# Projecting the third attention's keys inside the first routed layer, and gathering its rows further ahead

### What is the reference?

```python
def routed_layer_1(x, gate_w, w1, w2, w3):          # L1_ffn: top 2 of 8 experts, no capacity
    scores = softmax(x2d @ gate_w.T); top_scores, sel = top_k(scores, 2)
    order = argsort(sel.reshape(-1), stable=True); token = order // 2
    xr = x2d[token] * top_scores_sorted[:, None]
    for e in range(8):
        h = silu(xe @ w1[e]) * (xe @ w3[e]); out += h @ w2[e]
    return zeros.at[token].add(out)

def cross_attention_2(x, context, Wq, Wk, Wv, Wo, bo):   # 8 heads of 64 channels, 64 keys
    q, k, v = heads(x @ Wq), heads(context @ Wk), heads(context @ Wv)
    attn = softmax(einsum('bhnd,bhmd->bhnm', q, k) * 64 ** -0.5)
    return merge(einsum('bhnm,bhmd->bhnd', attn, v)) @ Wo + bo

x = x + L0_xattn(layernorm(x), ctx) ; x = x + L0_ffn(layernorm(x))
x = x + L1_xattn(ctx, layernorm(x)) ; x = x + routed_layer_1(layernorm(x))
x = x + cross_attention_2(layernorm(x), ctx)
x = x + L2_ffn(layernorm(x))                         # top 2 of 8 experts, 1024 rows each
x = x + L3_xattn(layernorm(x), ctx) ; x = x + L3_ffn(layernorm(x))
```

### What does the change do?

- The key projection (`a2_wk`) leaves the attention's `project`, with its ScalarE copy and the load of the context pair. It is done for all 16 pairs in the first routed layer: 6 of the 32 half pairs ahead of the counts of the last group, 26 behind them. Each half pair is two matmul calls of 256 columns into one of three PSUM banks and one ScalarE copy of 512 columns.
- The keys of pairs 0 to 7 stay in SBUF (the tile KV). Those of pairs 8 to 15 are stored to DRAM, 512 KB a pair, and loaded again in the attention. The loads of the context pairs and these stores stand on SyncE's queue ahead of the loads of the expert rows.
- GpSimd issues the gathers of three tiles ahead of the pipeline and then alternately one and two tiles a step.

```diff
+AHEAD = NT // 2
+KEPT = AHEAD // 2
+FILLS = 2 * AHEAD
+FILLED = (0, 0, 0, 0, 0, 6)
@@ attention2_mixture_stage
-        cK = sb("cK", [P, 2, 2, P])
+        kept = net.KV[:, :, :].rearrange("p (i a) n -> p i (a n)", a=NT // KEPT).rearrange("p i (j t) -> p i j t", j=4)
-        pQ, pK, pV, pT = [ps(n, [P, 512]) for n in ("pQ", "pK", "pV", "pT")]
+        pQ, pX, pV, pT = [ps(n, [P, 512]) for n in ("pQ", "pX", "pV", "pT")]
+            for p in range(2):
+                sp.wait_ge(net.s_keys[p], 16 * ((AHEAD - KEPT) // 2))
             def load_keys(i, p):
-                free(sp, s_k, i, per=2)
-                sp.dma_start(cK[:, p], pairs[i]).then_inc(s_cK[p], 16)
+                if i >= KEPT:
+                    if i >= KEPT + 2:
+                        sp.wait_ge(s_S, 2 * i - 2)
+                    sp.dma_start(k[:, p].rearrange("p j t -> p (j t)"), net.dram["keys_ahead"][i - KEPT]
+                                 ).then_inc(s_k[p], 16)
...
+            def gather(u):
+                if u >= IN_FLIGHT:
+                    combine.arrive(pool, u - IN_FLIGHT)
+                combine.gather(u)
+
+            def gather_ahead(u, p):
+                lo = min(3 + u + u // 2, NT)
+                for t in range(lo, min(4 + u + (u + 1) // 2, NT)):
+                    gather(t)
+
+            for t in range(3):
+                gather(t)
             pipeline(pool, NT, [(3, lambda u, p: ln.pool_rstd(pool, u, p)),
-                                (0, lambda u, p: combine.gather(u)),
+                                (1, gather_ahead),
...
-                                (5, take_half(k, pK, s_k, s_ks)), (13, when_pair(apply))):
+                                (13, when_pair(apply))):
...
             def project(i, a):
                 pair = i // 2
-                landed(pe, s_cK, pair, pair % 2)
-                free(pe, s_ks, i, bufs=1)
-                for j in range(2):
-                    at = P * (2 * a + j)
-                    m = nc.tensor.matmul(pK[:, 2 * P * j:2 * P * j + 2 * P], w("a2_wk", at, at + P),
-                                         cK[:, pair % 2].rearrange("p a t -> p (a t)"), start=True, stop=True)
-                m.then_inc(s_k, 1)
                 pe.wait_ge(s_xts, i + 3)
...
             def scores(u, p):
                 done(pe, s_qs, u // 2 * 2 + 1)
-                done(pe, s_ks, u // 2 * 2 + 1)
+                i = u // 2
+                if i >= KEPT:
+                    landed(pe, s_k, i - KEPT, (i - KEPT) % 2)
+                keys = k[:, i % 2] if i >= KEPT else kept[:, i]
@@ mixture_stage (first routed layer)
+        pA = [pX, H[:, 4], H[:, 5]]
+            def load_context(i, p):
+                free(sp, s_made, i, per=2)
+                sp.dma_start(cT[:, p], pairs[i]).then_inc(s_cT[p], 16)
+
+            def send(i, p):
+                if i >= KEPT:
+                    done(sp, s_taken, i, per=2)
+                    sp.dma_start(net.dram["keys_ahead"][i - KEPT], keys[:, p]).then_inc(net.s_keys[p], 16)
+
+            pipeline(sp, AHEAD, [(0, load_context), (1, send)], straight=True)
             pipeline(sp, n, [(3, load_down), (0, load_rows), (1, load_up)])
...
+            def take_keys(lo, hi):
+                for f in range(lo, hi):
+                    i, half = divmod(f, 2)
+                    cols = slice(512 * half, 512 * half + 512)
+                    done(act, s_made, f)
+                    if half == 0 and i >= KEPT + 2:
+                        act.wait_ge(net.s_keys[i % 2], 16 * ((i - KEPT) // 2))
+                    nc.scalar.activation(kept[:, i, cols] if i < KEPT else keys[:, i % 2, cols], pA[f % 3][:, 0:512],
+                                         ACT.Copy).then_inc(s_taken, 1)
...
                 if g + 1 < len(GROUPS):
                     take_gt(g + 1)
+                take_keys(FILLED[g], FILLED[g + 1])
                 act.wait_ge(s_arg, g + 1)
...
+            take_keys(FILLED[-1], FILLS)
...
+            def project_keys(lo, hi):
+                for f in range(lo, hi):
+                    i, half = divmod(f, 2)
+                    if half == 0:
+                        landed(pe, s_cT, i, i % 2)
+                    free(pe, s_taken, f, bufs=3)
+                    for j in range(2):
+                        at = P * (2 * half + j)
+                        k = nc.tensor.matmul(pA[f % 3][:, 2 * P * j:2 * P * j + 2 * P], w("a2_wk", at, at + P),
+                                             cT[:, i % 2].rearrange("p a t -> p (a t)"), start=True, stop=True)
+                    k.then_inc(s_made, 1)
...
                 if g + 1 < len(GROUPS):
                     gates(g + 1)
+                project_keys(FILLED[g], FILLED[g + 1])
                 pe.wait_ge(s_sel, g + 1)
...
+            project_keys(FILLED[-1], FILLS)
             pe.wait_ge(s_rank, len(GROUPS))
+            pe.wait_ge(s_taken, FILLS)
@@ kernel
+    dram["keys_ahead"] = nc.dram_tensor("keys_ahead", (AHEAD - KEPT, P, 8 * P), F32).ap()
```

More of the change, by code:

```diff
@@ L1101, in attention2_mixture_stage @@
         pZ = pT
-        H, pX, pY = SO, pK, pT
+        H, pY = SO, pT
         s_ones, s_bo = sem("ones"), sem("bias_added")
-        s_cK = [sem("cK_even"), sem("cK_odd")]
+        s_k = [sem("k_even"), sem("k_odd")]
         s_cV = [sem("cV_even"), sem("cV_odd")]
-        s_xt, s_xts, s_q, s_qs, s_k, s_ks = [sem(n) for n in ("xt", "xt_out", "q", "q_out", "k", "k_out")]
+        s_xt, s_xts, s_q, s_qs = [sem(n) for n in ("xt", "xt_out", "q", "q_out")]
         s_v, s_vs, s_S, s_mx, s_sub, s_exp = [sem(n) for n in ("v", "v_out", "scores", "max", "sub", "exp")]
@@ L1138, in _ @@
             clear_stale(net, sp)
-            pairs = net.dram["ctxT"].rearrange("(i a) d t -> i d a t", a=2)
+            for p in range(2):
+                sp.wait_ge(net.s_keys[p], 16 * ((AHEAD - KEPT) // 2))
             def load_keys(i, p):
-                free(sp, s_k, i, per=2)
-                sp.dma_start(cK[:, p], pairs[i]).then_inc(s_cK[p], 16)
+                if i >= KEPT:
[3 more added lines that the diff above has]
+                                 ).then_inc(s_k[p], 16)
             def load_values(u, p):
@@ L1509, in scores @@
                             i = nc.tensor.matmul(S[t, half, T * j:T * j + T], q[r, u // 2 % 2, j, at],
-                                                 k[r, u // 2 % 2, j, at], start=True, stop=True)
+                                                 keys[r, j, at], start=True, stop=True)
                 i.then_inc(s_S, 1)
@@ L1561, in _ @@
             pe.wait_ge(s_zn, NT)
-            pe.wait_ge(s_ks, NT)
             pe.wait_ge(s_zts, NT)
@@ L2195, in mixture_stage @@
         pX, pY = ps("pX", [P, 512]), ps("pY", [P, 512])
+        cT, keys = sb("cT", [P, 2, 2, P]), sb("keys", [P, 2, 8 * P])
+        kept = net.KV[:, :, :].rearrange("p (i a) n -> p i (a n)", a=NT // KEPT)
+        s_cT = [sem("cT_even"), sem("cT_odd")]
+        s_made, s_taken = [sem(k) for k in ("keys", "keys_out")]
         s_up, s_down = [sem("up_even"), sem("up_odd")], [sem("down_even"), sem("down_odd")]
@@ L2247, in _ @@
             sp.dma_start(down[:, 0, :], own[:, UP:WB]).then_inc(s_down[0], 16)
+            pairs = net.dram["ctxT"].rearrange("(i a) d t -> i d a t", a=2)
+            def load_context(i, p):
[6 more added lines that the diff above has]
+            pipeline(sp, AHEAD, [(0, load_context), (1, send)], straight=True)
             pipeline(sp, n, [(3, load_down), (0, load_rows), (1, load_up)])
@@ L2700, in build @@
         net.s_late_x = [ctx.enter_context(nc.semaphore(f"tiles_from_{lo}_loaded")) for lo, _ in PIECES[1:]]
+        net.s_keys = [ctx.enter_context(nc.semaphore(f"keys_ahead_{p}")) for p in ("even", "odd")]
         net.s_fill = ctx.enter_context(nc.semaphore("slots_zeroed"))
```

### What did one profiled run look like?

One profiled execution on the slowest core, in us unless ns is written; L12 is line 12 of the kernel. 1 busy time (PEld: TensorE's weight loads), 2 busy tenths in 40 slices (PEclk: granted clock), 3 DMA queues, 4 the chain that ended last, 5 costly groups with the idle time before them and its releaser, 6 DMA issues. The chain is left out here.

```text
span 1632.9 us, 43718 instructions
## 1 busy us (share of the span) xinstructions
PE 1324.6 (81%) x15232; PEld 1022.8 (63%) x15232; DVE 1050.9 (64%) x3243; ACT 849.4 (52%) x2251; POOL 538.1 (33%) x974
## 2 busy tenths in 40 slices
PE   6999988999499996309999499999469947778887
PEld 3677754655366665308999377777359936556665
DVE  4788847899699998714444466775612226889655
ACT  2566645777577784502222155555124427777565
POOL 4555411111111102770000554564610047662332
PEclk9999995799799997558999799999779977889698
DMA  4432310000000000116767211111123311110001
GB/s 131 146 115 101 112 72 4 14 18 17 12 2 0 0 1 21 49 50 184 205 205 203 67 52 42 48 51 60 41 78 95 118 48 35 36 39 21 1 14 39
DMA packets 99441, 103.95 MB, mean 64 GB/s; under 512 B 11200, under 2 KB 82880, under 8 KB 99136
## 3 DMA queue, kind: packets, MB, share of 16 engines
q1 hardware_dynamic: 71488, 75.37, 14.8%
q0 software_dynamic: 8192, 16.79, 3.6%
q10 hardware_dynamic: 19584, 9.44, 2.0%
HBM read 64.86 MB, written 36.70 MB: 62 GB/s over the span
## 5 line engine op out<-in xcount | busy, mean ns | idle before, releaser
L2475 ACT ACTIVATE e_silu<-e_H 128x256 f32<-128x256 f32 x120 | 42.5, 382 | 163.6 <-DVE e_y L2430 89.7
L2564 PE MATMUL e_H<-e_xT,e_w_up 128*128 128x256 f32 x480 | 112.5, 385 | 0.0
L479 ACT ACTIVATE a_PT<-a_ST 128x1024 f32<-128x1024 f32 x64 | 65.5, 1023 | 77.9 <-PE a_ST L546 77.9
L434 DVE TENSOR_REDUCE a_mx<-a_S 128x8 f32<-128x1024 f32 x64 | 78.1, 1220 | 33.0 <-PE a_S L519 32.8
L2564 PEld LDWEIGHTS e_H<-e_xT,e_w_up 128*128 128x128 f32 x480 | 89.8, 194 | 11.0
L2417 DVE TENSOR_TENSOR e_h<-e_silu,e_H 128x256 f32<-128x256 f32 x120 | 47.6, 419 | 58.6 <-ACT e_silu L2475 58.5
L1412 ACT ACTIVATE a_h<-a_SO,a_w_down 128x256 f32<-128x256 f32 x128 | 50.2, 474 | 65.3 <-PE a_SO L1580 63.0
L519 PE MATMUL a_S<-a_qkM,a_qk 32*128 32x512 f32 x256 | 79.1, 696 | 6.1 <-DVE a_mx L434 6.1
L1328 DVE COPY a_rowsT<-a_pK 128x256 f32<-128x256 f32 x32 | 13.6, 424 | 108.2 <-PE a_pK L1569 108.2
L1353 ACT ACTIVATE a_xT<-a_pQ 128x128 f32<-128x128 f32 (+1 forms) x44 | 14.3, 325 | 119.2 <-PE a_pQ L1442 85.7
L1181 POOL DMA_INDIRECT slots_in<-R,r_put x64 | 63.0, 984 | 36.6 <-DVE r_put L1298 19.4
(11 more groups left out here) (426 smaller groups left out, 4166.9 us busy)
## 6 DMA issues: line engine op xcount, KB each, us to landing
slots_in<-Y SPq DMA_DIRECT2D x32, 512.0 KB, 3.2
e_w_up<-in_f_dram SPq DMA_DIRECT2D x40, 384.0 KB, 3.1
e_w_down<-in_f_dram SPq DMA_DIRECT2D x40, 192.0 KB, 2.9
e_rows<-slots_in SPq DMA_DIRECT2D x40, 128.0 KB, 2.7
slots_out<-e_y ACTq DMA_DIRECT2D x40, 128.0 KB, 2.7
a_rows<-slots_in SPq DMA_DIRECT2D x32, 128.0 KB, 2.1
slots_out<-a_y ACTq DMA_DIRECT2D x32, 128.0 KB, 1.9
W<-in_wpack_dram SPq DMA_DIRECT2D x1, 3276.5 KB, 11.6
```

Of the source, the lines that this page charges most:

```text
L434: nc.vector.tensor_reduce(mx[:, p % 2, 2 * half:2 * half + 2], S[:, :, :].rearrange("p g (h k) -> p g h k", k=D), AX, ALU.max).then_inc(s_ ...
L479: nc.scalar.activation(PT[:, p % 2, 2 * half:2 * half + 2].rearrange("p g h k -> p g (h k)"), ST[:, :, :], ACT.Exp, scale=SCALE).then_inc( ...
L2564: i = nc.tensor.matmul(H[:, banks * p + b, CHUNK * c:CHUNK * (c + 1)], up[:, p, at:at + P], xT[:, p, :], start=True, stop=True)
```

### How fast was the old version?

| what | value |
|---|---|
| time of three runs | 1627.96, 1629.52, 1636.19 us |
| profiled execution | 1634.7 us, span 1632.9 us, mean granted TensorE clock 0.883 |
| TensorE busy (matmuls) | 1324.6 us, 81% of the span |
| VectorE, ScalarE, GpSimd busy | 1050.9, 849.4, 538.1 us |
| first scatters of routed layer 1 to its last | up to 732.2 us |
| third attention with the second routing | 910 to 1194 us |
| GpSimd gathers, `Y<-slots_out` and `R<-slots_out` | 64 each, mean 1021 and 988 ns |
| ScalarE copy to `a_xT` | 44, mean 325 ns |
| 512 KB direct DMA, issue to landing | 3.2 us (median of 32) |
| 128 KB direct load of `e_rows`, issue to landing | 2.7 us (median of 40) |

### What did the forecast say?

TensorE was taken as the limit in the third attention (busy 39.2 of 40 us) and as idle behind GpSimd's scatters in the first routed layer. 1629.5 - 8 (attention) + 5 (routed layer) gave about 1626 us, range 1611 to 1640.

### Did it help?

The kernel now needs 0.78% more time.

The changed kernel takes 1643.0 us (median of seven runs, 1642.4 to 1650.22), the kernel before 1634.46 us beside it (seven runs). The ratio is 1.0078 with a 95% interval of 1.0054 to 1.0101: slower by 0.8%, and above the forecast range of 1611 to 1640 us.

What follows compares the result with a forecast made beforehand.

Steps and rivals of the forecast that it cites:

- The late start: Start of the third attention: first reciprocal deviation stands behind six tiles' gathers instead of three, 7.6 us later.
- the late start would be mostly made up: Third attention: GpSimd leads until about step 20, some 5 us late; then 8 to 15 us gained to step 36.
- what a step loses: Third attention: removed key matmuls worth 0.92 us a step, less about 0.4 for the uncovered xT copy, leaving about 0.5.
- Where gathers and scatters met: Third attention: 2 to 3 us more gained where GpSimd's gathers and scatters had met.
- The key queue: First routed layer: stores and context loads share the expert rows' queue, 4 us a pair; first rows come 8 us later.
- The warm TensorE: First routed layer: key matmuls leave TensorE warm, so the first hidden layer takes 2.76 us instead of 5.03.
- The rival on the slow side: Key queue at 5 us a pair and slow attention start not made up: 1641 us; chance of slower 0.24.
- The second part: Third attention: the slow-side alternative's claim that the slow start isn't made up; 1641 us together with the 5 us queue.

### Why was the prediction wrong?

The forecast was 1626 us, a gain of 8 us in the third attention less 5 us in the first routed layer. The kernel takes 1643.0 against 1634.46 us, and the main cause is the new order of the gathers. Put alone into the kernel before, it raised the time from 1632.55 to 1647.49 us (ratio 1.0094, 1.0064 to 1.0124); with the gathers issued as before and the keys still projected ahead, the kernel took 1631.64 us (ratio 0.9995, 0.9972 to 1.0019).

**The late start was forecast, and its size was right at the first tile.** The prediction said that the first reciprocal deviation would stand behind six tiles' gathers instead of three, 7.6 us later. It did, by 7.5 us: TensorE's first transpose came 16.2 us after the first gather, where it had come after 8.6 us. The next tiles lost as much again. A step cost GpSimd one and a half tiles of gathers, 4.6 us (its deviations of tiles 0 and 2, two steps apart, began at 931.98 and 941.12) against 3.3, and VectorE sat idle for them in front of most tiles up to tile 10. By tile 9 the attention was 15.1 us behind (64.7 against 49.6 us after the first gather). TensorE's granted clock stayed low for longer as well: it was 1.00 from 931 us on before, and 0.50 until 962 us after. What share of the 15.1 us that has was not separated; with the new gathers alone the clock was first at 1.00 from 947 us, and tile 9 still came at 64.7 us.

**The step that failed: that the late start would be mostly made up.** The prediction had GpSimd leading until about step 20 and the attention then some 5 us late, followed by a gain of 8 to 15 us. Neither came: GpSimd led only until about tile 10 (step 13), at step 20 (tile 17) TensorE was 12.6 us late and not 5 (114.5 against 101.9 us after the first gather), and from there to tile 31 it won back 1.9 us. Making up the delay needs steps that are afterwards well shorter than the old ones. With the gathers alone changed they were not: tiles 9 to 31 took 149.3 us, exactly as before, and the 15.1 us stood to the end of the stage (16.4 us there). With the keys moved as well, the same tiles took 145.0 us, so 4.4 us came back of 15.1. The delay in the fill was paid once and whole where the engine that leads afterwards kept its pace.

**The term that was mis-sized: what a step loses.** The prediction priced the removed key matmuls at 0.92 us and took 0.4 us off for the copy of xT that they had covered, which left 0.5. (Over the 16 steps that it counted, 0.5 us makes 8 us. Its net gain of 8 us, behind 5 us of delay and with 2 to 3 us from elsewhere, needs 10 to 11.) The matmuls took 0.87 us. Without them the query projection starts 0.75 us after the second transpose instead of 0.97 us, and it takes 0.96 instead of 0.86 us. That is 0.12 us of TensorE's time a step, not 0.5. Another 0.17 us a step, on average, came from ScalarE's copy of the keys, which is gone too: steps that had alternated between 6.50 and 6.83 us became 6.38 us each. In the kernel before, this copy and the pair norm stood in front of the copy of the transposed probabilities, and TensorE sat idle for 0.28 us in every second step, after its product with the values. With the key matmuls put back as dead work the step was 6.50 us, 0.12 more than without them. With the scores moved behind the transposes, so that other work covered the copy, the step fell to 5.84 us and the kernel with the keys ahead went from 1631.64 to 1617.47 us. So the mechanism was as forecast, and the uncovered copy cost almost the whole of the gain.

**Where gathers and scatters met, nothing was won.** The prediction counted 2 to 3 us for it. Tiles 21 to 31 took 69.1 us before (1040.88 to 1109.99) and 69.1 us with the new gathers alone (1056.93 to 1126.01). GpSimd's load there was not what held the step, so taking gathers out of it was worth nothing, and that was the only return for the slow start.

**The key queue: the net cost was about right, by two misses that partly cancel.** Forecast were 4 us a pair, the last copy at 742 us, rows 8 us late, a first hidden layer of 2.76 us at a warm clock, and a net cost of 5 us. Measured were loads every 3.1 us behind the stores, the last copy ended at 739.4 us, rows 4.2 us later relative to the last scatter, and 4.1 us over the stage. The warm TensorE did not last: it sat idle for 4.66 us, its granted clock fell from 1.00 to 0.50, and its first hidden layer took 4.42 us, against 5.03 us before and 2.83 us for the next one. The three other kernels with the keys ahead paid 3.0, 5.0 and 7.8 us from first scatter to first gather, and the one without them nothing (263.4 us, as before). Their first rows came 2.8, 5.1 and 7.4 us later behind the last scatter than before, so the stage pays what the first rows are late; why the queue ends later in one than in another stays open. With the gathers as before, the time did not change within 0.3%. In its profile the stage cost 7.8 us and the attention gained 3.1; the code ahead of the first scatter, which was not changed, happened to take 6.7 us less there (640.9 against 647.6 us; granted clock 0.93 against 0.91 in the first 500 us), so that one profile doesn't show the two as equal.

**The chances.** The rival on the slow side was named with its two parts, a longer queue and a slow start not made up, at 1641 us. The second part alone happened: the slow start was not made up, while the loads came every 3.1 us and not every 5. The Trainium skill, page "Perfetto Trace Analysis", section "DMA Instruction — SWDGE (GPSIMD)", states that a GpSimd DMA's time in the profile is the generation of its descriptors and not the moving of the data. The trace agrees: in the kernel before, VectorE first used the rows of tile 0 at 915.13 us, 1.9 us after their second gather had ended in the profile. The lead of three tiles was thus enough to cover it, and issuing more ahead of the first layer norm bought no earlier start.

### What carries over to other kernels?

Work issued ahead on an in-order engine stands in front of the first thing that the other engines wait for: count the instructions between the stage's start and that thing, here twelve instead of six, at 1.26 us each. Issuing ahead only behind it avoids that (an order that was not run here). Before a piece of work is removed from the leading engine, look at what its next instruction waits for; if it is a copy of what was just computed, other independent work has to take the place (of the 0.87 us of key matmuls, 0.12 us a step arrived without it, 6.50 to 6.38 us, and 0.66 us with it, 6.50 to 5.84). And a pipeline catches up only by the difference between its old and new pace, which is read from the starts of two steps, not from busy shares.

### What did the runs show that was not expected?

- A TensorE that is 38.3 to 39.2 of 40 us busy by the profile gave up 0.87 us of matmuls a step for 0.12 us of time. Put back, they cost 0.12 us again.
- The steps before alternated between 6.50 and 6.83 us, by ScalarE's pair norm in every second step together with the key copy; without the copy the pair norm costs nothing.
- Granted clock: it was 1.00 in the key matmuls from 735 to 741 us and fell to 0.50 within the 4.66 us of idle time that followed, though TensorE had been busy for 21 of the 30 us from 710 to 740 us. The first hidden layer took 4.42 us, between the 5.03 us of before, nearly all of it at 0.50, and the 2.76 us at 1.00.
